# Narrow blocks' middle layer turned by a transposing DMA; left-over full blocks to the first experts; gathers in another order

## The edit

Full blocks beyond the 25 wide units are now left over from the first experts instead of the last. TensorE's transposes and both copies out of PSUM are gone; SyncE turns each narrow unit's hidden layer with one DMA from SBUF to SBUF. GpSimd gathers in another order. VectorE computes the gather's rows while wide units 15 and on run, instead of 8 and on.

```diff
-            link(dve.tensor_scalar(wide_end[:, 1:E + 1], full_end, float(WIDES), None, ALU.min))
+            link(dve.tensor_scalar(wide_end[:, 1:E + 1], full_end, full_end[:, E - 1:E], float(WIDES),
+                                   ALU.subtract, ALU.add))
+            link(dve.tensor_scalar(wide_end[:, 1:E + 1], wide_end[:, 1:E + 1], 0.0, None, ALU.max))
...
+    COMBINE = WIDES * 3 // 5
...
-        ps_t = [pb(f"ps_t{i}", [P, 512]) for i in range(2)]
-        turned = [t[:, :].bitcast(fp16)[:, 0:H].rearrange("p (k t) -> p k t", t=P) for t in ps_t]
...
-            for u in range(NU):
+            def load(u):
...
+            def turn(s):
+
+                sp.wait_ge(s_hlo, chunks(WIDES + s + 1))
+                if s >= T_SLOTS:
+                    sp.wait_ge(s_y_ps, WIDES + s - T_SLOTS + 1)
+                sp.dma_start_transpose(h_t[:, s % T_SLOTS, :, :],
+                                       h_both[:, s % T_SLOTS, :, :].rearrange("p h n -> p (h n)")
+                                       ).then_inc(s_ht[s % T_SLOTS], 16)
+
+            for u in range(NU):
+                load(u)
+                if u >= WIDES + BU:
+                    turn(u - WIDES - BU)
+            for s in range(NARROWS - BU, NARROWS):
+                turn(s)
...
-            for i in range(PARTS):
+            early = PARTS - 2
+            for i in range(early):
                 low_rows(i)
                 if i >= 1:
                     add_own(i - 1)
-            add_own(PARTS - 1)
-            for i in range(PARTS):
+            for i in range(early - 1):
                 add_high(i)
+                if i == 0:
+                    add_own(early - 1)
+            for i in range(early, PARTS):
+                low_rows(i)
+                add_high(i - 1)
+                add_own(i)
+            add_high(PARTS - 1)
...
-            def turn(s):
-
-                pe.wait_ge(s_hlo, chunks(WIDES + s + 1))
-                if s >= 1:
-                    pe.wait_ge(s_thi, s)
-                    pe.wait_ge(s_tlo, s)
-                for h in range(2):
-                    for k in range(HC):
-                        last = pe.transpose(turned[h][:, k, :], h_both[:, s % T_SLOTS, h, k * P:(k + 1) * P],
-                                            ident16[:, :])
-                last.then_inc(s_turned, 1)
-
             def second_narrow(s, e):
 
                 pe.wait_ge(s_ready_2, e + 1)
                 pe.wait_ge(s_y, WIDES + max(0, s - 1))
-                pe.wait_ge(s_thi, s + 1)
-                pe.wait_ge(s_tlo, s + 1)
+                pe.wait_ge(s_ht[s % T_SLOTS], landed(s, T_SLOTS))
...
-                if s >= 1:
-                    turn(s - 1)
-            turn(NARROWS - 1)
...
-                    act.wait_ge(s_turned, s - T_SLOTS + 1)
+                    act.wait_ge(s_ht[s % T_SLOTS], landed(s - T_SLOTS, T_SLOTS))
...
-            def copy_turned(s):
-
-                act.wait_ge(s_turned, s + 1)
-                if s >= T_SLOTS:
-                    act.wait_ge(s_y_ps, WIDES + s - T_SLOTS + 1)
-                act.activation(h_t[:, s % T_SLOTS, 0:HC, :], turned[0], ACT.Copy).then_inc(s_thi, 1)
...
-            def copy_turned(s):
-
-                dve.wait_ge(s_turned, s + 1)
-                if s >= T_SLOTS:
-                    dve.wait_ge(s_y_ps, WIDES + s - T_SLOTS + 1)
-                dve.tensor_copy(h_t[:, s % T_SLOTS, HC:2 * HC, :], turned[1]).then_inc(s_tlo, 1)
...
-                    if b >= WIDES // 3:
-                        combine((b - WIDES // 3) * HC + hc)
+                    if b >= COMBINE:
+                        combine((b - COMBINE) * HC + hc)
```

More of the change, by code:

```diff
@@ L1190, in experts @@
         s_h_used = sem("b_h_used")
-        s_turned = sem("b_turned")
-        s_thi = sem("b_thi")
-        s_tlo = sem("b_tlo")
+        s_ht = [sem(f"b_ht{i}") for i in range(T_SLOTS)]
         s_y_ps = sem("b_y_ps")
@@ L1510, in _ @@
                         high_wide(WIDES - 1, HC - 1)
-                if s >= 1:
-                    copy_turned(s - 1)
             high_narrow(NARROWS - 1, TH - 1)
-            copy_turned(NARROWS - 1)
             for s in range(NARROWS - Y_LAG - 1, NARROWS):
```

## The program it belongs to

```python
x = x + _L0_gnn_ref(_layernorm(x), adj, Wq, Wk, Wv)       # 4096 x 256
xf = _layernorm(x)
weights, indices = jax.lax.top_k(xf @ gate_w.T, 2)        # of 8 experts
weights = softmax(weights)
for e in range(8):
    h = silu(xf @ w1[e].T) * (xf @ w3[e].T)               # hidden width 768
    y = h @ w2[e].T
    out = out + combine[:, e:e + 1] * y
x = x + out
```

## Where the time went without the edit

| what | us |
|---|---|
| median of 3 runs | 1286.88 (1286.06 to 1288.24) |
| the profiled execution, time / span | 1288.89 / 1287.2 |
| TensorE busy, whole span | 1191.8 (93%) |
| GpSimd busy, whole span | 448.9 (35%) |
| TensorE busy in 1160 to 1260 of the span | 100.0 of 100 |
| first and last start of a narrow second layer's matmul | 1148.8, 1272.6 |
| narrow units' transposes, TensorE's 252 together, by mean duration | 219 ns each, overlapping |

### Profiler output for the unedited kernel

The page is one execution under the profiler, slowest core; times in us unless marked ns, Lnnn a source line. Parts: engine busy times, 40 slices in busy tenths (PEclk is TensorE's granted clock), DMA queues, the critical chain, the costliest instruction groups (busy, mean ns, idle before and its releaser), DMA issues. The chain is left out here.

```text
span 1287.2 us, 29278 instructions
## 1 busy us (share of the span) xinstructions
PE 1191.8 (93%) x10676; PEld 1011.8 (79%) x10676; DVE 938.4 (73%) x1702; ACT 676.3 (53%) x1070; POOL 448.9 (35%) x373
## 2 busy tenths in 40 slices
PE   1899999999999999999999986299989999999995
PEld 1788888888888888888888865288868888866663
DVE  4879999999999999999999985433494333344442
ACT  2846666666666666666656654234434344345452
POOL 3500004302320330232033137589997000440486
PEclk7999999999999999999999998599999999999998
DMA  9601022112221220220221031455543212482498
GB/s 316 212 19 49 15 53 67 43 59 51 59 61 33 69 77 15 75 69 28 62 63 43 10 116 56 125 149 162 149 135 91 48 42 51 103 153 42 102 155 187
DMA packets 155655, 109.93 MB, mean 85 GB/s; under 512 B 70720, under 2 KB 148800, under 8 KB 155520
## 3 DMA queue, kind: packets, MB, share of 16 engines
q1 hardware_dynamic: 128208, 60.17, 18.5%
q0 software_dynamic: 16912, 38.02, 12.2%
q10 hardware_dynamic: 10400, 9.87, 2.3%
HBM read 57.49 MB, written 37.03 MB: 73 GB/s over the span
## 5 line engine op out<-in xcount | busy, mean ns | idle before, releaser
L621 PE MATMUL ps_out<-val_hi,p_hi 128*128 128x257 f16 x1024 | 282.6, 276 | 4.9 <-DVE x_io L881 4.1
L621 PE MATMUL ps_out<-val_hi,p_lo 128*128 128x257 f16 x1024 | 280.4, 274 | 0.0
L594 PE MATMUL ps_scores<-qT_hi,kT_lo 128*128 128x256 f16 x1024 | 279.1, 273 | 0.0
L594 PE MATMUL ps_scores<-qT_lo,kT_hi 128*128 128x256 f16 x1024 | 279.1, 273 | 0.0
L594 PE MATMUL ps_scores<-qT_hi,kT_hi 128*128 128x256 f16 x1024 | 279.0, 272 | 0.0
L621 PE MATMUL ps_out<-val_lo,p_hi 128*128 128x256 f16 x1024 | 278.9, 272 | 0.0
L1531 DVE SCALAR_TENSOR_TENSOR ps_ab<-act_a,ps_ab 128x256 f32<-128x256 f32 x213 | 91.4, 429 | 243.7 <-ACT act_a L1462 243.3
L771 ACT ACTIVATE e_sb<-t_sb,scales 128x1024 f32<-128x1024 f32 x128 | 147.2, 1150 | 169.5 <-DVE t_sb L1016 169.4
L1333 PE MATMUL ps_ab<-xs_both,w_hi 128*128 128x256 f16 x1200 | 206.1, 274 | 21.6 <-DVEq L1527 21.6
L452 POOL TENSOR_SCALAR rstd<-mv 128x2 f32<-128x2 f32 x16 | 14.5, 903 | 555.1 <-DVE mv L894 555.1
L1462 ACT ACTIVATE act_a<-ps_ab 128x256 f32<-128x256 f32 x213 | 81.8, 384 | 233.7 <-PE ps_ab L1333 189.4
(11 more groups left out here) (223 smaller groups left out, 2144.9 us busy)
## 6 DMA issues: line engine op xcount, KB each, us to landing
stage<-in_adj SPq DMA_DIRECT2D x64, 256.0 KB, 2.9
stage<-in_w_t POOLq DMA_DIRECT2D x21, 768.0 KB, 5.3
ys_d<-zero SPq DMA_DIRECT2D x7, 1152.0 KB, 11.4
ys_d<-y_sb ACTq DMA_DIRECT2D x25, 256.0 KB
t_sb<-in_x SPq DMA_DIRECT2D x8, 512.0 KB, 8.2
x_io<-in_x SPq DMA_DIRECT2D x16, 256.0 KB, 3.5
x_d<-x_io SPq DMA_DIRECT2D x16, 256.0 KB, 2.2
ys_d<-y_sb ACTq DMA_DIRECT2D x21, 128.0 KB
```

Of the source, the lines that this page charges most:

```text
L594: last = pe.matmul(ps_s[n % 2][:, s, :], kT[a][:, c, kt * P:(kt + 1) * P], q_t[w][:, r, c, :], start=(i == 0), stop=(i == len(terms) - 1))
L621: last = pe.matmul(ps_o[q][:, 0:width], (p_hi, p_lo)[a][:, slot, s * QB + q * P:s * QB + (q + 1) * P], val[w][:, kt, 0:width], start=(g == ...
```

## Forecast, written ahead of the run

GpSimd's late gathers were taken to set the end: last awaited rows near 1255, plus 7.4 for four high gathers and 6 for landing and writing, gives 1268; half of a second part's 7.4 gives 1272 us, range 1261 to 1296.

## On the chip

Change in run time: +2.8%.

| | before | changed |
|---|---|---|
| median, us | 1288.23 (6 runs) | 1325.24 (6 runs, 1319.23 to 1330.24) |
| ratio to before, 95% interval | 1 | 1.028 [1.025, 1.0311] |
| span of the profiled execution | 1287.2 | 1324.1 |
| its device time | 1288.89 | 1325.86 |

A forecast was written before the change was run, and what follows sets the result against it.

The forecast's parts named there:

- left-over blocks now belong to the first expert: Sharing of full blocks: the first expert's units come first, so parts 0 to 4 need few late units; no separate size.
- It should just hide: Narrow stage: turning DMA, landing in 6 to 8 us, fits the about 9 us before the second layer two units later.
- slack of 9: Narrow stage: about 9 us between a unit's last low half and its use by the second layer two units later.
- The strongest way to the other side: Narrow stage: turning DMA takes 14 us, units about 8.5 instead of 5.85, 56 us more, end about 1328 us.
- what leaves TensorE: Narrow stage: twelve transposes leave each of 21 units, 14 us; last second layer ends about 1259 instead of 1273.
- GpSimd's 59 us of high gathers behind all low ones: End of kernel before: 32 high gathers, from 1221.63 to 1281.1, follow all low ones; reordering puts parts 0 to 4 earlier.
- four high gathers after the last unit, or eight: End: after the last unit holding tokens four high gathers remain, 7.4 us, or eight if part 6 waits too.
- 13 to 21 had been forecast behind the last awaited rows: End: after rows land near 1255, four or eight high gathers, 7.4 us per four, then 6 us landing and writing.

## Afterwards

### Why the prediction was wrong

The forecast was 1272 us with a range of 1261 to 1296; the kernel took 1325.24, against 1288.23 before. It is slower for two reasons, each shown by a run. The first wide unit waits for its expert's weights, which costs 24.7 us. And the turning DMA, the transposing transfer from SBUF to SBUF that stands in for TensorE's transposes, running beside GpSimd's gathers and residual transfers, does not hide, which costs 16.2 us even after what leaves TensorE is counted.

- **Missed outright: what else the new sharing of full blocks moves.** The prediction said only that left-over blocks now belong to the first expert, whose units come first, so that most parts need few late units. It gave the start of the wide stage no term and didn't ask which expert that stage then starts with. Expert 0 lost all its wide units, the stage begins with expert 1, and GpSimd splits the weights one expert after the other: the first wide matmul starts at 852.3 us instead of 827.6. With nothing changed but the order in which weights are prepared, from expert 1 on, the start went to 824.8 and the time from 1325.24 to 1291.14 us. With TensorE turning in both, the same edit was worth 1309.02 - 1283.91 = 25.1 us, the 24.7 of the traces.
- **"It should just hide": this step failed by the size of the landing.** The prediction took 6 to 8 us for the turning DMA, from a load of a third of its size that took 4.0, and set it against a slack of 9. With GpSimd's gathers and residual transfers held back until the last second layer, it lands in 3.7 us, better than that. Beside them it took 16.0 us in the first units (median of three; 5.1 over all 21), and TensorE waited 26.8 us for it in all. The slack was smaller than 9 as well: where TensorE runs without a gap, the last low half is done at 1227.11, the DMA is issued at 1227.15, and its use follows at 1234.17, 7 us later. With the gathers held back the narrow stage took 127.2 us instead of 160.3, so running the two side by side costs 33.1 us there; 24.4 of them are waits, and in the rest TensorE ran slower, two second layers after long waits taking 4.02 us in place of 1.97. With TensorE turning again and all else kept, the whole took 1309.02 us, 16.2 less.
- **How much the turning DMA costs depends on what runs beside it.** In the kernel before with only the turning exchanged, where GpSimd pauses from 1144 to 1189, it cost 4 us (1292.55 against 1288.43); with the weights prepared from expert 1 on, 7.2 us (1291.14 against 1283.91); in the changed kernel 16.2. A busier row would not have warned either: with TensorE turning beside the same gathers, the loads of 1155 to 1180 landed in 3.4 us. They took 8.7 only once the turning DMAs ran among them, so that it is the sum of both that makes them late.
- **The strongest way to the other side** was named as a DMA that does not hide, at 1328 us. That its time lies near the measured one is chance, since it gave 56 us to this cause alone and nothing to the weights.
- **Right: what leaves TensorE.** 14 us were forecast from 21 x 0.67. A unit does take 5.85 us where nothing disturbs it, and the undisturbed stage is 138.4 - 127.2 = 11.2 us shorter; 2.4 us of the rest are waits of the last second layers, behind which no more first layers run that could cover them.
- **Missed: the later computation of the gathers' rows is worth 8 us.** The prediction gave it nothing. Before, it ran while GpSimd was splitting weights and its instructions of 128x512 took up to four times as long; moved behind that, the wide stage is 298.7 us instead of 306.9. It takes the same 298 to 299 us in every kernel that has the later placing, and 307 in the two that do not.
- **Half right: the end.** GpSimd's 59 us of high gathers behind all low ones are indeed gone from the end. But "four high gathers after the last unit, or eight" was too few. Part 7's low gathers had to wait for a late unit and began at 1285.68; behind them stood part 6's high ones, a residual transfer of 10.6 us, and part 7's high ones. From there to the end of the span it is 38 us, where 13 to 21 had been forecast behind the last awaited rows. Part of this is the stalls again: with TensorE turning, part 7's low gathers began at 1272.01, though the stage had begun at the same time. The prediction had looked at the high gathers' waits and not at the low ones', nor at the residual that must lie between the two.

By events the parts add up: +24.7 for the weights, -8.2 for the wide stage, +21.9 for the narrow one (33.1 of stalls and slower work, less 11.2 of transposes), -1.5 at the end, 36.9 us in all. Along the chain of waits, which leaves TensorE 25 us before its last second layer, the last two are +8.0 and +12.4: the stalls reach the time partly through the later gathers. Without both costs, with the weights in the right order and TensorE turning, the rest of the change is worth 1288.92 - 1283.91 = 5 us: the 8 us of the wide stage, less 3 us of a longer end (17.4 us instead of 14.3).

### What to carry to other kernels

When a change alters which piece of work comes first, ask whether what that piece needs is prepared first as well; the price of an unchanged order of preparation was 25 us here. When work is moved from a compute engine to DMA, a landing time from a quiet stretch says little (3.7 us against 16.0), and one from a busy stretch without the new transfers may say no more (3.4 us for the loads, 8.7 with them): add the new traffic to what already runs there, and compare the sum with what the engines have been seen to carry. A gain that has to pass through a chain of dependent transfers at the end should be summed over the whole chain from the last piece's landing on.

### What the runs showed of the hardware

The turning DMA of 128 rows by 1536 fp16 values, SBUF to SBUF, lands in 3.7 us (median) when only loads and the units' writes run beside it, and in 16.0 us (median of three) beside gathers and 512 KB residual transfers, at a DMA busy share of 1.2 to 1.3 against 0.63. The harm is mutual: the gathers into x_rest landed in 8.0 us instead of 4.7, and all together moved 155 GB/s in 1160 to 1200, less than the 164 without the turning DMA. Its issue on SyncE, 1.44 us undisturbed, then took up to 9.54 us. The transfers had been issued by different engines, and that kept none of them apart. The Trainium skill's page "DMA: Bandwidth & Descriptors", section "Issuing engines are not separate DMA queues", says the same: transfers of the scalar, sync and gpsimd engines end on the same 16 DMA engines and interleave. The traces agree with that: a load issued on SyncE landed in 2.7 us with GpSimd's transfers held back and in 8.7 with them.

VectorE was slowed by GpSimd's splitting of weights: 128x512 comparisons and products of 682 ns took 1.16 to 2.80 us beside it, and a 1x64 instruction of two inputs and 202 ns took 2.35. The Trainium skill's page "GPSIMD Engine Reference", section "8. Key points", has GpSimd sharing its SBUF interfaces with VectorE, with contention for VectorE instructions in a 2-port performance mode or with two SBUF inputs. The rows with two inputs agree. A 1x64 instruction with one input was slowed as well, 2.46 us instead of 0.175; whether it ran in such a mode, no run here shows.

After TensorE had stood for 8 us (one wait, of 7.93 us, up to 1182.53), its granted clock in 1180 to 1190 was 0.65 and a second layer of 18 matmuls took 4.02 us instead of 1.97; with GpSimd's transfers held back and no stall, the clock was 1.00 from 1160 to 1200.
